# Router logits from four extra columns of the two projections, in place of transposed normalised rows

## The chip, the cores and the metric

The kernel runs on one core of a Trainium2 chip. Its time is device microseconds from launch to end, the median of several executions; less is better. The core has five engines that each run their own list of instructions in order: PE (TensorE, matrix products), DVE (VectorE), ACT (ScalarE), POOL (GpSimd) and SP (SyncE, here only an issuer of transfers). They hand work to one another by semaphores. An engine that waits holds up everything that stands behind the waiting instruction in its own list.

## The reference, cut to what matters

One transformer block on x of 8 batches by 512 tokens by 256: attention with 16 heads and a "line memory" beside it, a layer norm, a routed FFN with 4 experts of which each token takes 2, and a last layer norm.

```python
h = x + (seq_out + gated * mem_val) @ out_w.T + out_b
x1 = layernorm(h)                       # (h - mean) / sqrt(var + eps)
logits = x1 @ wr + br                   # wr is 256 x 4
topk_vals, topk_idx = top_k(logits, 2)
gates = softmax(topk_vals)
y_e = gelu(x1 @ w1[e] + b1[e]) @ w2[e] + b2[e]
out = layernorm(x1 + sum over the two chosen of gates * (y_sel - c_sel + c_sum))
```

`gated` is a mean over heads of a sigmoid of memory scores times a sigmoid of `x @ memg_w.T + memg_b` (16 columns, the gates of the memory). The logits are sums over the 256 columns of normalised rows.

## The kernel before

**Stages and steps.** A batch passes through three steps. In step i, part "ab" belongs to batch i (queries, the row maxima of its scores), part "c" to batch i-1 (values, lines, scores, exponentials, memory) and part "t" to batch i-2 (the attention output, output projection, layer norm, router logits, rank, scatter into the experts' slots). The order within a step is one list written out by hand, `stages_of_a_step()`, from which each engine takes the stages that it has a part in. Steps 0 and 1 are unrolled, steps 2 to 5 are two rounds of a loop, 6 to 8 are unrolled again. Step 0 has only part ab. The last batch's part t has no step of its own: `stages_of_the_tail()` gives each of its stages a place among the FFN's tiles, as (tile, point). The FFN takes 35 tiles of rows gathered from the slots, in the order of the experts.

**The path of the logits.** For each of the four blocks n of 128 tokens of a batch: `projection` n is `output_projection` on PE (L1464: two fp32 matmuls z x w_o into PSUM) and `residual` on DVE (L1907), which adds the product to `res`, the tile that already holds x plus the output bias. `layernorm` 0 to 3 on DVE make the mean and rs = 1/sqrt(var + eps), `normalise` n on ACT (L1098) makes x1 in place in `res`. Then `x1_rows` n on PE (`x1_to_rows`, two fp32 transposes at L1472) and ACT (L1126, PSUM to x1_t). `logits` on PE (`route`) waits for all four and runs 16 fp32 matmuls with 4 columns (L1481), and on DVE (`choose`, L1950 to L1974) adds b_r, ranks the four logits of each token and picks two. `gates` on ACT (L1162) makes the softmax. `rank` on PE (L1490, L1492) counts the tokens ahead of each, and on DVE (`place_rows`, L1980 to L1997) makes slot numbers. Eight indirect DMAs of POOL (`scatter`, L884) write the rows of `res`, with 4 columns behind their 256 for weight and token, into the slots.

In the list of a step x1_rows stand behind normalise 3 and scores 24 to 26, and logits stand behind scores 28 and gates 0; between them DVE has maxima 8 to 13. In the tail they stand at tiles 15 to 17, rank and scatter at tile 18.

**Around it.** `res` has two halves by the step's parity. `load_residual` on POOL (L875) fetches x_tok of a batch at the end of its step ab, when the scatter of the batch that used the half before is through (`scattered`); L913 then adds the output bias. `lines_in` n on PE (L1321, f16 in three passes, 64 and 208 columns) makes the line projections and, as the last 16 columns, the gates of the memory; `lines_out` n on ACT copies the 16 columns to gate_raw (L1135) and the rest to pts (L1136), and raises ln_done, which lines_in of the block after waits for. DVE adds the gates' bias at L2077.

**The row maxima.** PE makes scores with a causal mask (`maxima` n, L1406) into one of three PSUM banks, and DVE reduces each bank (L2008). PE's maxima n may start when DVE has read n-3. When all are through, PE transposes them (L1421), ACT makes a row of them, SP sends it to a row of the keys' tile (L668), and the scores (L1366) of the batch start.

**The head.** SP issues, one after another: inputs and constants, the first queries' rows, the loads of the rows with keys and queries (L682 to L686), load_x(2) (L599) and decays_out (L619). In step 0, PE runs queries 0 and 1 of batch 1, queries 2, maxima 0, queries 3 (L1286, six matmuls each), then the other maxima.

Of the kernel before, what the change touches and what calls it, by code (L numbers as in the profile page):

```python
# [26 lines left out]
COL_END = 1296  # L27
# [16 lines left out]
ROW = D + 4  # L44
# [13 lines left out]
def stages_of_a_step():  # L58
# [28 lines left out]
def stages_of_the_tail():  # L87
# [18 lines left out]
        (15, 0): [("x1_rows", 0), ("store", 0)], (15, 1): [("x1_rows", 1)],  # L106
        (16, 0): [("x1_rows", 2)], (16, 1): [("x1_rows", 3)],
        (17, 0): [("logits", 0)], (17, 1): [("gates", 0)],
        (18, 0): [("rank", 0)], (18, 1): [("late_table", 0), ("scatter", 0)],
        (19, 0): [("late_table", 1)], (19, 1): [("late_table", 2)], (20, 0): [("late_table", 3)], (20, 1): [("late_table", 4)],  # L110
        (21, 0): [("late_table", 5)],
# [66 lines left out]
def attention_and_ffn(nc, x_tok, x_tr, w_proj, qk_bias, v_bias, mem_bias, gate_bias, mem_scale, iter_mix, decay_logits, w_out,  # L178
                      out_bias, w_route, b_route, w_1, b_1, w_2, b_2, out):
    ctx = ExitStack()  # L180
    with ctx:
# [26 lines left out]
        arena_b = sb("arena_b", [P, 59552 // 4], F32)  # L208
# [11 lines left out]
        w_stage, _ = carve(arena_b, 0, (KC, COL_END), F32)  # L220
# [90 lines left out]
        w_o = sb("w_o", [P, KC, D], F32)  # L311
        w_r = sb("w_r", [P, KC, E], F32)
        b_r = sb("b_r", [P, E], F32)
        bias_parts = sb("bias_parts", [P, 2, D], BF16)
# [62 lines left out]
        for n in range(2):  # L377
# [8 lines left out]
        gate_raw = sb("gate_raw", [P, C, H], F32)  # L386
# [5 lines left out]
        x1_t = z_t  # L392
# [36 lines left out]
        small_tables_ready, small_tables_done, turned = map(sem, ("small_tables_ready", "small_tables_done", "turned"))  # L429
        small_in, w_in, w_rest_in, const_in, act_const, w_hi_done, dve_const, decay_set, decay_chain, tab_out, tab_in, rows_init = map(sem, (  # L430
# [20 lines left out]
        res_done, x1_done, x1_out_s, x1t_ready, x1t_done, lg_ready, lg_done = map(sem, (  # L451
            "res_done", "x1_done", "x1_out_s", "x1t_ready", "x1t_done", "lg_ready", "lg_done"))
# [29 lines left out]
        def run(mine, i, ab, c, t):  # L482
# [3 lines left out]
                     "first_rows": at == B, "load_w2": at == 0, "nothing": at == 1}  # L486
            for stage in ("o_tokens", "memory_gates", "z", "z_rows", "projection", "layernorm", "seed", "normalise", "x1_rows", "logits", "gates", "rank"):
                parts[stage] = t
# [103 lines left out]
        def _(sp):  # L592
# [18 lines left out]
            sp.dma_start(w_o[:, :, :], w_out).then_inc(const_in, 16)  # L611
# [84 lines left out]
            def step(i, par, ab, c, t):  # L696
# [1671 lines left out]
```

## Time and profile before

| | |
|---|---|
| median of 3 runs | 1018.24 us (1017.45 to 1020.08) |
| span of the profiled execution, first to last instruction | 1016.7 us |
| mean granted TensorE clock, of full speed | 0.963 |
| a middle step (2 to 7) | about 66 us |
| step 8 | 514 to 575 us |
| routed FFN with the last batch's part t, and the end | from 575 us on |

The profiled execution's own time is its span; it lies 1.5 us under the median of the runs. The profile is one execution, so sums are made on its rows and set against its span. A timeline row gives the start in us, the duration in us, the engine (PE matmul, PEld weight load, an engine's name with q for an issue of a transfer), the line, the operation, the tiles written and read, and how many instructions of one kind the row joins; in square brackets stands how long the engine had been idle and what released it. The ends of matmuls are modelled, and neighbours overlap, so what a matmul costs is read from the distance between starts.

### The profile page before, as it was taken

To read this page: it belongs to the slowest core of one execution; us is meant where nothing else is said; L and a number is where in the kernel's file an instruction comes from. 1 tells how busy PE (TensorE), PEld (TensorE's weight loads), DVE (VectorE), ACT (ScalarE), POOL (GpSimd) and SP (SyncE) were. 2 spreads that over 40 slices of the span, in tenths; PEclk is the share of its full clock that TensorE was granted. 3 is DMA by queue.
4 is the path that set the end of the run, shared out by engine and by line. 5 is a ranking of instruction groups with operands and counts; after the bars stand their busy time and mean duration, and the time that the engine had idled before them with its cause. 6 is when DMAs were issued, how large, how long until landed. Compare 5 with 4: busy or idle time off the path is not lost. (4 is left out here: it accounts for less than half of the span.)

```text
span 1016.7 us, 26592 instructions
## 1 busy us (share of the span) xinstructions
PE 918.7 (90%) x7976; PEld 671.6 (66%) x7977; DVE 733.4 (72%) x2689; ACT 594.7 (58%) x1357; POOL 430.7 (42%) x413
## 2 busy tenths in 40 slices
PE   3788999998999999999997988999999999999960
PEld 1244666656656666576664777888889978898850
DVE  5628789887898898889986678765654775555564
ACT  4147455564564555645556667676686756666663
POOL 7417144474273544734437624332223253232333
PEclk9779999999999999999999989999999999999985
DMA  4876203304124133040030632232233233233265
GB/s 151 254 205 153 57 23 95 96 26 139 52 68 122 43 95 96 23 146 22 27 142 21 243 135 41 44 53 44 44 52 71 39 85 54 46 51 50 44 187 181
DMA packets 60086, 89.48 MB, mean 88 GB/s; under 512 B 8636, under 2 KB 49488, under 8 KB 58928
## 3 DMA queue, kind: packets, MB, share of 16 engines
q1 hardware_dynamic: 44952, 61.80, 20.8%
q0 software_dynamic: 13728, 21.90, 11.4%
q10 hardware_dynamic: 1280, 4.19, 1.2%
q8 instruction: 68, 1.11, 0.5%
q14 instruction: 58, 0.48, 0.2%
HBM read 52.26 MB, written 35.47 MB: 86 GB/s over the span
## 5 line engine op out<-in xcount | busy, mean ns | idle before, releaser
L2008 DVE CUSTOM_DVE_ANT_0 junk<-sm,mask_ts 128x512 bf16<-128x512 f32 (+3 forms) x512 | 219.7, 486 | 60.4 <-PE sm L1406 58.8
L1146 ACT ACTIVATE arena_b<-st 128x512 f32<-128x512 f32 x320 | 180.3, 598 | 107.1 <-PE st L1368 106.0
L988 POOL DMA_INDIRECT sums<-arena_b x64 | 112.5, 1758 | 255.1 <-DVE arena_b L2242 245.0
L2204 DVE TENSOR_TENSOR arena_b<-arena_b 128x256 f16<-128x256 f32 (+1 forms) x280 | 116.6, 430 | 98.8 <-ACT arena_b L1222 96.5
L1366 PE MATMUL st<-arena_a 128*128 128x384 f16 (+3 forms) x512 | 126.4, 304 | 11.7 <-DMA arena_a<-max_row 7.6
L1406 PE MATMUL sm<-arena_a 128*128 128x512 f16 (+3 forms) x512 | 112.9, 309 | 12.6 <-DVE maxes L2008 5.0
L1557 PE MATMUL st<-arena_b,arena_a 128*128 128x256 f16 (+1 forms) x840 | 113.9, 273 | 6.4 <-DVE arena_b L1888 4.9
L1570 PE MATMUL pv<-arena_a,arena_b 128*128 x816 | 113.3, 276 | 0.0
L1557 PE MATMUL sm<-arena_b,arena_a 128*128 128x256 f16 (+1 forms) x840 | 110.5, 268 | 0.0
L1570 PE MATMUL sm<-arena_a,arena_b 128*128 x792 | 109.9, 275 | 0.0
L1218 ACT ACTIVATE arena_b<-sm,arena_b 128x256 f32<-128x256 f32 (+1 forms) x140 | 65.5, 468 | 66.1 <-PE sm L1557 50.0
L884 POOL DMA_INDIRECT slots<-res,slot_i x64 | 62.8, 981 | 89.8 <-DVE slot_i L1997 72.4
L1218 ACT ACTIVATE arena_b<-st,arena_b 128x256 f32<-128x256 f32 (+1 forms) x140 | 65.2, 466 | 60.3 <-PE st L1557 50.1
L1368 PE MATMUL st<-mask_st,ident_b 128*128 128x128 bf16 x512 | 95.2, 220 | 0.0
L1557 PEld LDWEIGHTS st<-arena_b,arena_a 128*128 x840 | 80.7, 99 | 18.6 <-issue 8.1
L1366 PEld LDWEIGHTS st<-arena_a 128*128 128x128 f16 x512 | 50.4, 98 | 63.5 <-ACT arena_b L1146 19.2
L1386 PE MATMUL pv<-arena_b 128*32 128x512 f32 (+3 forms) x1024 | 87.2, 441 | 0.0
L1570 PEld LDWEIGHTS pv<-arena_a,arena_b 128*128 128x128 f16 x816 | 80.1, 99 | 10.4 <-issue 0.2
L1557 PEld LDWEIGHTS sm<-arena_b,arena_a 128*128 x840 | 80.1, 98 | 9.5
L1570 PEld LDWEIGHTS sm<-arena_a,arena_b 128*128 128x128 f16 x792 | 77.0, 98 | 9.6
L1406 PEld LDWEIGHTS sm<-arena_a 128*128 128x128 f16 x512 | 41.8, 99 | 58.5 <-DVE maxes L2008 26.4
L1321 PE MATMUL ms<-arena_b 128*128 128x208 f16 (+2 forms) x576 | 72.5, 275 | 1.0 <-DVE zs L2090 0.8
(364 smaller groups left out, 1733.7 us busy)
## 6 DMA issues: line engine op xcount, KB each, us to landing
arena_b<-slots SPq DMA_DIRECT2D x32, 260.0 KB, 2.8
arena_a<-w SPq DMA_DIRECT2D x8, 1024.0 KB, 5.8
arena_b<-x_tr SPq DMA_DIRECT2D x8, 512.0 KB, 4.2
q_rows<-arena_b SPq DMA_DIRECT2D x32, 128.0 KB
k_rows<-arena_b SPq DMA_DIRECT2D x32, 128.0 KB
arena_a<-q_rows SPq DMA_DIRECT2D x32, 128.0 KB
arena_a<-k_rows SPq DMA_DIRECT2D x32, 128.0 KB
res<-x_tok POOLq DMA_DIRECT2D x8, 512.0 KB, 4.5
```

The costliest lines, as they stand in the source:

```text
L988: pool.indirect_dma_start(sums, bass.IndirectOffsetOnAxis(ap=token_now[:, 1 - par, m:m + 1], axis=0), y_out[1 - par][:, m, :], None, compu ...
L1146: act.activation(probs[:, q, :], st_ps[piece % 2][:, :], ACT.Exp, scale=SCORE_SCALE).then_inc(exp_done, 1)
L1218: act.activation(g_32[:, hc % 4, 0:rows], u_bank(hc)[:, 0:rows], ACT.Gelu, bias=b1_now[:, par, hc:hc + 1], scale=1.0 / W_SCALE).then_inc(g ...
L1321: last = pe.matmul(out, xs[b_par][:, kc, shift:shift + P], ws[:, kc, cols:cols + n_cols], start=start and kc == 0 and n == 0, stop=stop an ...
L1366: pe.matmul(out[:, at:at + width], ks[:, h % 2, h // 2, s * P:(s + 1) * P], qs[:, h // 2, s * P:T], start=m == 0, stop=False, skip_group_c ...
L1368: last = pe.matmul(out[:, at:at + P], ident_b[:, :], mask_st[:, :], start=False, stop=True, skip_group_check=True)
L1386: last = pe.matmul(out[32 * hl:32 * hl + 32, s * P:T], v_aug[:, s, 4 * g + hl, :], probs[:, slot, col:col + width], start=cls == 0, stop=c ...
L1406: last = pe.matmul(sm_ps[n % 3][:, at:at + width], qs[:, j, tile * P:(tile + 1) * P], ks[:, p, j, 0:width], start=m == 0, stop=True, skip_ ...
L1557: last = pe.matmul(u_bank(hc)[:, 0:rows_in_tile(t)], w_by_expert[:, up_expert, at:at + P], xs[par][:, kc, 0:rows_in_tile(t)], start=kc == ...
L1570: last = pe.matmul(y_ps[1 - par][:, m * D:(m + 1) * D], gs[1 - par][:, hc, m * P:(m + 1) * P], w_by_expert[:, down_expert, at + lo * CHUNK ...
L2008: last = dve.tensor_tensor_reduce(junk[:, n % 3, at:at + width], sm_ps[n % 3][:, at:at + width], mask_ts[:, T - width:T], 1.0, NEG, ALU.ad ...
L2204: dve.tensor_tensor(g_lo[par][:, hc, 0:rows], g_32[:, hc % 4, 0:rows], g_hi[par][:, hc, 0:rows], ALU.subtract).then_inc(hid_done, 1)
```

## The change

Mean and scale are taken out of the matrix product: x1 @ wr = rs * (h @ wc), where wc is wr with the mean of each of its columns taken off. And h @ wc splits into x @ wc, which becomes four more columns of lines_in (`COL_ROUTE`, 1296 to 1300, high and low f16 parts), and z @ (out_w.T @ wc), which becomes four more columns of w_o and so of the output projection. `res` carries both sums in its columns 256 to 259; choose multiplies them by rs.

Step 0 makes these weights in a new stage `router`: part 0 (mean of wr on PE, centred and split on DVE) stands ahead of queries 2, part 1 (out_w.T @ wc) behind maxima 5, part 2 (the biases) behind maxima 10. SP loads w_out in its other order and the output bias in columns (`router_weights_in`), in step 0 ahead of decays_out. PE's router 0 waits for both loads, and for one more memset of POOL.

x1_rows are gone on PE and ACT, route on PE, and the add of gate bias on DVE: the bias of gates and logits is one bf16 matmul of 20 columns at the end of lines_in, the gates go to sg directly. In the list, logits moves from behind scores 28 to behind scores 24, so choose on DVE comes ahead of maxima 8; gates moves to behind scores 26; rank stays. In the tail logits moves from (17, 0) to (15, 0), and gates, rank, scatter and the late tables two tiles up with it.

```diff
 # stages_of_a_step
-        ("late_maxima_rows", 0), ("queries", 2), ("layernorm", 3), ("maxima", 0), ("queries", 3), ("load_w2", 0), ("scores", 18),
+        ("late_maxima_rows", 0), ("router", 0), ("queries", 2), ("layernorm", 3), ("maxima", 0), ("queries", 3), ("load_w2", 0), ("scores", 18),
...
-        ("values", 4), ("normalise", 0), ("maxima", 4), ("normalise", 1), ("normalise", 2), ("maxima", 5), ("scores", 22),
-        ("scores", 23), ("first_weights", 1), ("maxima", 6), ("maxima", 7), ("normalise", 3), ("x1_rows", 0), ("scores", 24),
-        ("x1_rows", 1), ("values", 5), ("maxima", 8), ("maxima", 9), ("scores", 25), ("maxima", 10), ("scores", 26), ("x1_rows", 2),
-        ("x1_rows", 3), ("first_weights", 2), ("scores", 27), ("maxima", 11), ("maxima", 12), ("maxima", 13), ("scores", 28),
-        ("gates", 0), ("logits", 0), ("values", 6), ("scores", 29), ("scores", 30), ("maxima", 14), ("memory", 0), ("memory", 1),
+        ("values", 4), ("normalise", 0), ("maxima", 4), ("normalise", 1), ("normalise", 2), ("maxima", 5), ("router", 1), ("scores", 22),
+        ("scores", 23), ("first_weights", 1), ("maxima", 6), ("maxima", 7), ("normalise", 3), ("scores", 24),
+        ("logits", 0), ("values", 5), ("maxima", 8), ("maxima", 9), ("scores", 25), ("maxima", 10), ("scores", 26), ("router", 2), ("gates", 0),
+        ("first_weights", 2), ("scores", 27), ("maxima", 11), ("maxima", 12), ("maxima", 13), ("scores", 28),
+        ("values", 6), ("scores", 29), ("scores", 30), ("maxima", 14), ("memory", 0), ("memory", 1),
 # SP
+            def router_weights_in():
+                sp.dma_start(w_o_by_out, w_out_by_out).then_inc(router_in, 16)
+                sp.dma_start(out_b_cols[:, :], out_bias_cols).then_inc(router_in, 16)
...
                 if ab and not later(i, 1):
+                    router_weights_in()
                     decays_out()
 # POOL, scatter
                 pool.wait_ge(routed, n_of(i - 1))
+                pool.wait_ge(x1_done, n_of(4 * (i - 1)))
 # ACT, lines_out
                     if n == 0 and later(i, 2):
                         act.wait_ge(sq_done, n_of(b))
-                        act.wait_ge(memarg_done, n_of(b))
+                        act.wait_ge(memexp_done, n_of(b))
                     act.wait_ge(ln_ready, n_of(4 * b + n + 1))
                     bank = ms_ps[1]
-                    act.activation(gate_raw[:, place_of(n), :], bank[:, 256:256 + H], ACT.Copy, scale=1.0 / W_SCALE)
+                    if n == 0:
+                        act.wait_ge(res_in[1 - par], n_of(16 * half(b) + 16))
+                    act.activation(sg[:, 1, :].rearrange("p (h c) -> p h c", c=C)[:, :, place_of(n)], bank[:, ROUTE_AT:ROUTE_AT + H], ACT.Copy,
+                                   scale=1.0 / W_SCALE)
+                    act.activation(res_of[1 - par][:, n, D:DE], bank[:, ROUTE_AT + H:ROUTE_AT + ROUTE_COLS], ACT.Copy, scale=1.0 / W_SCALE)
 # PE, lines_in
+                    if n == 0 and not later(i, 2):
+                        pe.wait_ge(router_done, 3)
+                        pe.wait_ge(route_parts_done, 5)
                     project(out[:, 0:64], 1 - par, COL_W1, 64, 1 + n * P, True)
-                    last = project(out[:, 64:272], 1 - par, COL_LN, 208, 2 + n * P, False)
-                    last.then_inc(ln_ready, 1)
+                    project(out[:, 64:276], 1 - par, COL_LN, 212, 2 + n * P, False, False)
+                    pe.matmul(out[:, ROUTE_AT:ROUTE_AT + ROUTE_COLS], three_rows[:, :], route_parts[:, :], start=False, stop=True,
+                              skip_group_check=True).then_inc(ln_ready, 1)
 # PE, output_projection
-                        last = pe.matmul(out[:, 0:D], z_t[:, n, kc, :], w_o[:, kc, :], start=kc == 0, stop=kc == KC - 1)
+                        last = pe.matmul(out[:, 0:DE], z_t[:, n, kc, :], w_o[:, kc, :], start=kc == 0, stop=kc == KC - 1)
 # PE, in place of x1_to_rows and route
+                def router(part):
+                    out = st_ps[1]
+                    if part == 0:
+                        pe.wait_ge(router_in, 32)
+                        pe.wait_ge(route_set, 21)
+                        for kc in range(KC):
+                            last = pe.matmul(out[:, 0:E], one_of_d[:, 0:1].broadcast_to([P, P]), w_r[:, kc, :], start=kc == 0, stop=kc == KC - 1,
+                                             skip_group_check=True)
+                    elif part == 1:
+                        pe.wait_ge(router_done, 1)
...
+                    else:
+                        pe.wait_ge(router_done, 4)
...
 # DVE
+            def router(part):
+                dve.wait_ge(router_ready, part + 1)
+                if part == 0:
...
+                elif part == 1:
+                    dve.tensor_copy(w_o[:, :, D:DE], st_ps[1][:, 8:8 + KC * E].rearrange("p (k e) -> p k e", e=E)).then_inc(router_done, 1)
+                else:
+                    dve.tensor_scalar(route_bias[:, 0:H], gate_b[:, :], W_SCALE, None, ALU.mult).then_inc(router_done, 1)
+                    dve.tensor_scalar(route_bias[:, H:ROUTE_COLS], st_ps[1][:, 16:16 + E], W_SCALE, None, ALU.mult).then_inc(router_done, 1)
+                    dve.wait_ge(router_done, 6)
+                    parts_of(route_parts, route_bias, route_parts_done, 0)
 # DVE, residual and choose
-                    dve.tensor_tensor(res[:, n, 0:D], ms_bank(i, n)[:, 0:D], res[:, n, 0:D], ALU.add).then_inc(y_done, 1)
+                    dve.tensor_tensor(res[:, n, :], ms_bank(i, n)[:, 0:DE], res[:, n, :], ALU.add).then_inc(y_done, 1)
...
-                    dve.wait_ge(lg_ready, n_of(b + 1))
-                    dve.tensor_tensor(lg[:, :, :], ms_bank(i, 0)[:, 0:C * E].rearrange("p (n e) -> p n e", e=E),
-                                      b_r[:, :].unsqueeze(1).broadcast_to([P, C, E]), ALU.add).then_inc(lg_done, 1)
+                    r_chain(dve.tensor_tensor(lg[:, :, :], res[:, :, D:DE], rs[:, 1, :].unsqueeze(2).broadcast_to([P, C, E]), ALU.mult))
+                    r_wait()
+                    dve.tensor_tensor(lg[:, :, :], lg[:, :, :], b_r[:, :].unsqueeze(1).broadcast_to([P, C, E]), ALU.add).then_inc(lg_done, 1)
```

## Rows read from the trace of the kernel before

**Rows 1.** The page, section 1: busy us, share of the span, instructions, of each engine.

```profile
PE 918.7 (90%) x7976; PEld 671.6 (66%) x7977; DVE 733.4 (72%) x2689; ACT 594.7 (58%) x1357; POOL 430.7 (42%) x413
```

**Rows 2.** Busy time by stretch: stretch, length, busy us (instructions) by engine, PEclk, DMA share, GB/s.

```profile
184.00:250.10 66.10, 64.46 (x561) 41.10 (x557) 56.86 (x218) 37.09 (x84) 33.24 (x33) 1.00 0.28 82
...
514.00:575.00 61.00, 54.75 (x493) 35.77 (x490) 46.85 (x154) 36.21 (x81) 31.61 (x29) 1.00 0.31 109
575.00:830.00 255.00, 243.75 (x2183) 213.84 (x2182) 169.83 (x570) 178.00 (x401) 90.44 (x56) 0.98 0.34 72
```

**Rows 3.** Chain of waits, tail, 775 to 787 us: start us, us, what.

```profile
779.07 0.22 PE ms L1472 x2
...
784.52 1.68 PE ms L1481 x16
```

**Rows 4.** Timeline of PE in the tail: start us, us, engine, line, operation, tiles, form, count.

```profile
797.01 0.24 PE L1492 MATMUL ms<-taken,ones_b 128*128 128x16 bf16 x4
```

**Rows 5.** Chain of waits, tail, 826 to 840 us.

```profile
835.53 0.66 PE ms L1299 x4
836.19 1.28 PE st L1557 x6
```

**Rows 6.** Timeline of DVE, step 2, maxima 7 to 14; in brackets idle time and releaser.

```profile
162.11 0.08 DVE L2008 DVE_READ_ACCUMULATOR2_ANT maxes<- 128x1 f32 x1
162.55 0.56 DVE L2008 CUSTOM_DVE_ANT_0 junk<-sm,mask_ts 128x384 bf16<-128x384 f32 x1 [0.36 <-PE sm L1406]
...
163.25 0.42 DVE L2008 CUSTOM_DVE_ANT_0 junk<-sm,mask_ts 128x256 bf16<-128x256 f32 x1
...
167.18 0.18 DVE L1950 TENSOR_TENSOR lg<-ms,b_r 128x16 f32<-128x16 f32 x1 [0.47 <-PE ms L1481]
...
169.61 0.42 DVE L2008 CUSTOM_DVE_ANT_0 junk<-sm,mask_ts 128x256 bf16<-128x256 f32 x1
```

**Rows 7.** Timeline of PE, step 2, the same stretch.

```profile
164.11 0.97 PE L1406 MATMUL sm<-arena_a 128*128 128x512 f16 x5
...
165.25 1.90 PE L1481 MATMUL ms<-w_r,z_t 128*128 128x4 f32 x16
167.07 1.06 PE L1386 MATMUL pv<-arena_b 128*32 128x512 f32 x8
```

**Rows 8.** Timeline, lines_out of steps 1, 3, 5: ACT, POOL and PE.

```profile
68.98 0.22 ACT L1135 ACTIVATE gate_raw<-ms 128x16 f32<-128x16 f32 x1
...
70.75 1.41 POOL L913 TENSOR_TENSOR res<-res,out_b 128x256 f32<-128x256 f32 x2 [4.70 <-DMA res<-x_tok]
...
195.88 0.21 ACT L1135 ACTIVATE gate_raw<-ms 128x16 f32<-128x16 f32 x1
195.95 0.42 ACT L1136 ACTIVATE pts<-ms 128x256 f32<-128x256 f32 x1
...
196.62 2.96 POOL L913 TENSOR_TENSOR res<-res,out_b 128x256 f32<-128x256 f32 x4 [3.73 <-DMA res<-x_tok]
...
196.76 0.87 PE L1321 MATMUL ms<-arena_b 128*128 128x64 f16 x12
...
331.70 0.21 ACT L1135 ACTIVATE gate_raw<-ms 128x16 f32<-128x16 f32 x1
...
333.64 1.58 POOL L913 TENSOR_TENSOR res<-res,out_b 128x256 f32<-128x256 f32 x2 [3.79 <-DMA res<-x_tok]
```

**Rows 9.** Timeline of PE, step 0.

```profile
28.58 1.47 PE L1286 MATMUL ms<-arena_b 128*128 128x512 f16 x6 [0.27 <-DVE arena_b L1676]
33.83 0.55 PE L1406 MATMUL sm<-arena_a 128*128 128x512 f16 x1 [3.78 <-DMA arena_a<-k_rows]
34.17 2.77 PE L1286 MATMUL ms<-arena_b 128*128 128x512 f16 x6
```

**Rows 10.** Timeline of SP's queue, step 0.

```profile
36.02 0.43 SPq L619 DMA_DIRECT2D decay_rows<-o_t  x1
```

**Rows 11.** DMA issues, 0 to 40 us: tiles, engine, operation, count, KB each, median us to landing.

```profile
w_o<-w_out SPq DMA_DIRECT2D x1, 256.0 KB, 4.0
...
decay_rows<-o_t SPq DMA_DIRECT2D x1, 24.0 KB, 4.0
```

**Rows 12.** Timeline of PE, end of step 0.

```profile
51.42 0.60 PE L1421 MATMUL sm<-ident,maxes 128*16 128x128 f32 x2 [1.40 <-DVE maxes L2008]
...
55.40 0.61 PE L1366 MATMUL st<-arena_a 128*128 128x512 f16 x1 [2.95 <-DMA arena_a<-max_row]
```

More of the change, by code:

```diff
@@ L26 @@
 COL_QK, COL_VM, COL_W1, COL_LN = 0, 512, 1024, 1088
-COL_END = 1296
+COL_ROUTE = 1296
+COL_END = 1300
+DE = D + 4
 LN_EPS = 1e-5
@@ L105, in stages_of_the_tail @@
         (14, 0): [("normalise", 0), ("normalise", 1)], (14, 1): [("normalise", 2), ("normalise", 3)],
[L106 to L111, printed above, removed]
+        (15, 0): [("logits", 0), ("store", 0)], (15, 1): [("gates", 0)],
+        (16, 0): [("rank", 0)], (16, 1): [("late_table", 0), ("scatter", 0)],
+        (17, 0): [("late_table", 1)], (17, 1): [("late_table", 2)], (18, 0): [("late_table", 3)], (18, 1): [("late_table", 4)],
+        (19, 0): [("late_table", 5)],
     }
@@ L485, in run @@
             parts = {"late_maxima": c, "late_maxima_rows": c, "maxima": ab, "maxima_rows": ab, "queries": ab and at != B - 1, "split": ab and at not in (0, B - 1), "tables": at == 0, "turn": at == 1, "first_weights": at == B, "first_expert": at == B - 1,
-                     "first_rows": at == B, "load_w2": at == 0, "nothing": at == 1}
-            for stage in ("o_tokens", "memory_gates", "z", "z_rows", "projection", "layernorm", "seed", "normalise", "x1_rows", "logits", "gates", "rank"):
+                     "first_rows": at == B, "load_w2": at == 0, "nothing": at == 1, "router": at == 0}
+            for stage in ("o_tokens", "memory_gates", "z", "z_rows", "projection", "layernorm", "seed", "normalise", "logits", "gates", "rank"):
                 parts[stage] = t
@@ L1185, in step @@
                 if isinstance(i, int) and i == B + 1:
-                    return {"weights": weights, "z_rows": z_rows, "seed": seed, "normalise": normalise, "x1_rows": x1_rows, "gates": gate_exps,
+                    return {"weights": weights, "z_rows": z_rows, "seed": seed, "normalise": normalise, "gates": gate_exps,
                             "last_memory_gates": lambda _: memory_gates(i - 2)}
                 run({"first_weights": weights, "load_w2": load_w2, "nothing": c_out_of_psum, "split": split_next, "values_in": values_in, "seed": seed, "normalise": normalise,
-                     "queries": lambda m: queries(i + 1, m), "tables": small_tables, "turn": turn, "z_rows": z_rows, "x1_rows": x1_rows, "lines_in": lines_out,
+                     "queries": lambda m: queries(i + 1, m), "tables": small_tables, "turn": turn, "z_rows": z_rows, "lines_in": lines_out,
                      "scores": exps, "values": o_out, "gates": gate_exps, "maxima_rows": lambda _: maxima_rows(i, 0), "late_maxima_rows": lambda _: maxima_rows(i - 1, 1),
@@ L1335, in values_in @@
                     project(out[:, :], 1 - par, COL_VM, 512, 2 + n * P, True, False)
-                    pe.matmul(out[:, D:2 * D], three_rows[:, :], bias_parts[:, 0, :], start=False, stop=True, skip_group_check=True).then_inc(vm_ready, 1)
+                    pe.matmul(out[:, D:2 * D], three_rows[:, :], bias_parts[:, :], start=False, stop=True, skip_group_check=True).then_inc(vm_ready, 1)
                 def lines_in(n):
@@ L1463, in output_projection @@
                     for kc in range(KC):
-                        last = pe.matmul(out[:, 0:D], z_t[:, n, kc, :], w_o[:, kc, :], start=kc == 0, stop=kc == KC - 1)
+                        last = pe.matmul(out[:, 0:DE], z_t[:, n, kc, :], w_o[:, kc, :], start=kc == 0, stop=kc == KC - 1)
                     last.then_inc(op_ready, 1)
-                def x1_to_rows(n):
-                    b, res = i - 2, res_of[par]
-                    pe.wait_ge(x1_done, n_of(4 * b + n + 1))
-                    out = bank(n % 2, x1t_done, 4 * b + n + 1)
-                    for kc in range(KC):
-                        last = pe.transpose(out[:, kc * P:(kc + 1) * P], res[:, n, kc * P:(kc + 1) * P], ident[:, :])
-                    last.then_inc(x1t_ready, 1)
@@ L1508, in step @@
                 if isinstance(i, int) and i == B + 1:
-                    return {"z_rows": z_to_rows, "projection": output_projection, "x1_rows": x1_to_rows, "logits": route, "rank": rank,
+                    return {"z_rows": z_to_rows, "projection": output_projection, "rank": rank,
                             "o_tokens": o_to_tokens}
                 run({"nothing": expert_of_nothing, "queries": next_queries, "tables": small_tables, "values_in": values_in, "lines_in": lines_in, "z_rows": z_to_rows,
-                     "projection": output_projection, "x1_rows": x1_to_rows, "logits": route, "rank": rank, "scores": scores,
+                     "projection": output_projection, "router": router, "rank": rank, "scores": scores,
                      "values": values, "memory": memory, "o_tokens": o_to_tokens, "first_rows": lambda _: rows_of(0, 0),
@@ L1524, in _ @@
             for kc in range(KC):
-                last = pe.matmul(pv_ps[:, 0:D], v_b[:, kc:kc + 1].broadcast_to([P, P]), w_o[:, kc, :], start=kc == 0, stop=kc == KC - 1)
+                last = pe.matmul(pv_ps[:, 0:D], v_b[:, kc:kc + 1].broadcast_to([P, P]), w_o[:, kc, 0:D], start=kc == 0, stop=kc == KC - 1)
             last.then_inc(bias_ready, 1)
@@ L2121, in step @@
                             "o_tokens": o_out, "z": z, "last_memory_scores": lambda _: memory_scores(i - 2), "last_gates": lambda _: gates(i - 2), "early_table": early_table, "late_table": late_table}
-                run({"first_weights": weights, "first_expert": first_expert,
+                run({"first_weights": weights, "first_expert": first_expert, "router": router,
                      "queries": lambda m: queries(i + 1, m), "projection": residual,
```

96 lines of the change are left out of this document (50 added, 46 removed).

## The prediction

> **What bounds the kernel now.** I read four views, from the whole to the edge of each edit. The page's first section says which engine is busiest: PE, nine tenths of the span [rows 1]. An average over unlike stages decides nothing, so the second view is busy time by stage [rows 2]. In a middle step (184 to 250.1 us) PE works 64.46 of 66.10 us and DVE 56.86, so PE is the bound and DVE is close behind it. In step 8 (514 to 575) PE works only 54.75 of 61 us: there it waits for others. In the routed part (575 to 830) it works 243.75 of 255. So a microsecond of PE work that goes is worth a microsecond only in the middle steps and in the tail, and in a middle step only where DVE can follow. The third view is the timeline of single engines about each edited stage: it shows whether the next instruction waits for the work that goes. The fourth is the chain of waits in the tail.
>
> The span of the profiled execution is 1016.7 us. The median of the runs is 1018.24, 1.5 above it. I add differences to the median. About 0.3%, 3 us, is what a measurement can tell from no change.
>
> **PE work removed.** For each batch, 16 route matmuls of L1481 and 8 transposes of L1472 go. In the tail both stand on the chain of waits [rows 3]: 1.68 us for the 16, and 0.22 for each of the four pairs, so 1.68 + 4 x 0.22 = 2.56 us. In return four matmuls with at most 20 columns, four more columns in lines_in, and four more in the projection are issued. The nearest row for the narrow matmuls is L1492, four of them in 0.24 us with the end of the last one [rows 4], so 0.1 to 0.2; the four more columns I put at 0.05. Net per batch: -2.56 + 0.2 = about -2.35.
>
> **The tail (batch 7).** There the removed work is on the chain itself [rows 3], so it shortens by 2.35, and by 2.5 with a wait of DVE for L1481 that also goes. The stall about the scatter stays. The scatters hold up a scatter-add on POOL, and PE gets its next rows only at 835.53 and runs six matmuls in 1.28 us instead of 0.66 [rows 5]. All this sits at tile 18, the change puts it two tiles earlier, and nothing in it is shortened. I take -2.5; the stall could close (-4) or cost as much again at its new place (+4).
>
> **Steps 2 to 7: choose goes ahead of maxima 8.** This is where I expect most of the gain to be lost. Now DVE finishes maxima 7 at about 162.19, waits 0.36, runs 8 to 13, waits 0.47 for L1481, chooses from 167.18 to 169.6, and goes on with maxima 14 [rows 6]. Afterwards it runs choose directly after maxima 7: 2.43 us by these rows, plus 0.2 for one more small operation, so 162.11 + 2.63 = 164.74, and maxima 8 is read by 165.44 (0.70 from 162.55 to 163.25 now). There are three banks for the maxima, so PE's maxima 11 needs maxima 8 read. PE now begins 11 to 13 at 164.11 [rows 7], and without the 0.22 x 4 of transposes it would be there at about 163.2. It waits 2.2 us, until 165.44. Then 11 follows, 12 and 13 wait in turn for the reads of 9 (166.13) and 10 (166.74), and with the rest of 13 and scores 28 (0.6; 11 to 28 together take 1.14 now, until L1481 at 165.25) values 6 begins at about 167.4, where it is at 167.07 now [rows 7]. PE has lost its 2.35 and a third of a microsecond besides. With 0.1 for lines_in that is +0.4 a step, six times: **+2.4**. From below, DVE's idle pieces beside this stretch (0.36 and 0.47 [rows 6]) are about what DVE can give back, -0.8 a step, -5 in all; from above, twice the value taken, +5. In step 8 PE waits anyhow [rows 2]: I take 0.
>
> **Lines_out(0) waits for the residual rows.** The change lets ACT write four columns into the tile that the load of x_tok fills, so ACT waits for that load, and pts, which PE's lines_in(1) needs, is queued behind it. When the rows have landed is seen from L913 on POOL, which waits for them. Step 1: they are there at 70.75, and ACT comes at 68.98, so 1.77 late. Step 3: 196.62 against 195.88, 0.74 late [rows 8]. The other steps read in the same way give no lateness in 2 and 4, and 1.94 (333.64 against 331.70 [rows 8]), 1.2, 0.8 and 0.85 in 5 to 8. PE has a slack of about 0.4 before lines_in(1): pts ends at 196.37 and PE starts at 196.76 [rows 8]. So 1.4 in step 1 and 0.33 + 1.57 + 0.85 + 0.45 + 0.48 = 3.7 in the others: **+5.1**. It recurs, because the load is started by eight scatters and their landing, after rank, which isn't moved. The additional copy is cheap: two such instructions of ACT start 0.07 us apart [rows 8]. Bounds: 0, if other idle time takes it up, and +8.
>
> **The head.** The new stage router 0 is placed on PE before queries 2, and waits for two loads that SP issues only after load_x(2). Now queries 2 begins at 28.58, maxima 0 at 33.83 (it waits 3.78 for keys), queries 3 at 34.17, ending at 36.94 [rows 9]. SP issues decay_rows behind load_x(2) at 36.02 [rows 10], and that is the place of the first new load; the second comes 0.43 later. It can't be earlier: SP issues the loads of rows and load_x(2) until then. The nearest row for 256 KB is the load of w_o: 4.0 us to landing; the 24 KB that SP now issues in this place took 4.0 too [rows 11]. So PE may go on at about 36.45 + 4.0 = 40.5. Router 0 takes 0.4 by the price of L1481, queries 2 then 2.77 and not 1.47, since six matmuls after an idle stretch took 2.77 [rows 9], maxima 0 another 0.3, queries 3 again 2.77: it ends at 46.7 instead of 36.94, **+9.8**. If both run as fast as the first did, it is +7.2; with a landing 1.5 us later, +11.3.
> The Trainium skill has a shorter price for the load, in DMA: Bandwidth & Descriptors, section "Anatomy of one DMA — SWDGE (gpsimd) path": about 2.0 us and the bytes at 436 GB/s, which gives 2.6 us for 256 KB as an estimate where this trace's row for w_o has 4.0; by it the head would cost about 1.5 less.
> Nothing hides this. Behind queries 3 come DVE's maxima, without a break, until PE's transposition of them at 51.42, and the first scores wait for the maxima to come back, at 55.40 [rows 12]. Step 1 begins behind these scores. Also, routers 1 and 2 put eight small chained operations into this row of maxima. The nearest row is L1950, 0.18 us for 16 columns [rows 6]; with 0.02 to hand on that is 8 x 0.2 = **+1.6** (0.8 if they overlap as neighbours on one engine do, 2.9 with as much wait again).
>
> **Small edits.** POOL's new wait for x1_done and its new memset: x1_done is raised a stage before the gates that POOL waits for anyway. ACT's wait for memexp_done is for its own earlier work. The gate add on DVE (one per batch) goes, and 260 columns in the residual add replace 256: under 0.3 us a batch on an engine that here waits for PE. All 0.
>
> **The sum.** 9.8 + 1.6 + 5.1 + 2.4 - 2.5 = +16.4, so 1018.24 + 16.4 = 1034.6.
>
> **The rivals.**
> 1. Not slower: choose is absorbed. If DVE takes choose in its idle time, so that PE's maxima 11 does not wait, each of six steps really shortens by 2.35, -14. For it: PE's 64.46 of 66.10 [rows 2]. Against it: the three banks, and DVE without a break about maxima 7. It decides at maxima 11: PE ready at 163.2 and DVE's read at 165.44. Then 9.8 + 1.6 + 5.1 - 14 - 2.5 = 0, 1018; with no stall of lines_out 1013. Chance 0.16.
> 2. The head costs nothing: PE has slack there that the timeline doesn't show me, or the weights land before 33.8. For it: PE waits for keys until 33.83 [rows 9]. Against it: SP's place for the loads is after that. 16.4 - 11.4 = +5, 1023. Chance 0.14.
> 3. More waits than the sum has: the stall of lines_out at its upper bound (+8), the steps at +5, the head at +14: with -2.5 that is +24.5, 1043. Speaking for it is that PE after an idle stretch needs 2.77 us for the work of 1.47 [rows 9]; against it, that the steps' new wait of 2.2 is shorter than those of the head. Chance 0.12.
> 4. The change doesn't relieve PE in the tail, or makes the scatter's stall worse at tile 16: +4 instead of -2.5, 1041. For it: the stall is there [rows 5]; against it, rows for the tile after it are asked for with the same lead. Chance 0.08.
> The forecast has 0.50.
>
> **How the numbers follow.** Forecast, 3 and 4 lie at 1027 to 1043, 2 near 1023, 1 at 1013 to 1018. The range of 1016 to 1043 leaves out the lower half of 1 and the ends of 3. Faster by over 0.3% is the half of case 1 with no stalls and a shorter head: 0.12. Within 0.3% is the rest of it with a part of 2: 0.11. Slower has the rest, 0.77.
>
> **What would show it.** In the head: PE idle from about 30 to 40.5 before queries 2, and everything to the first scores 11 us later. In a middle step: a wait of about 2 us before maxima 11 for DVE, and a step as long as before. At lines_out(0): ACT idle on res<-x_tok in steps 1, 3, 5 to 8. In the tail: L1481 and L1472 gone, the tiles with the route 2.5 us shorter. The prediction is wrong if the middle steps shorten by 2 us each, or if step 1 begins when it did.

## The result and the profile after

The changed kernel takes 1065.73 us in the median of 4 runs (1063.16 to 1070.91), the kernel before 1019.16 beside it; the ratio is 1.047, 95% interval 1.044 to 1.050. It is slower by some 47 us, nearly three times what the sum said.

The page of the profile after, its span and first section, answers to [rows 1]:

```profile
span 1065.2 us, 26269 instructions
...
PE 921.8 (87%) x7836; PEld 658.2 (62%) x7837; DVE 756.5 (71%) x2700; ACT 590.7 (55%) x1357; POOL 434.6 (41%) x414
```

PE is busy 3 us more than before although work was taken from it, and the span is 48.5 us longer. So most of the time is waiting, and some is PE working at a lower clock (0.936 in the mean, 0.963 before). The view to read first is where the waits stand. Both kernels transpose the maxima twice a step (L1421 before, L1435 after), the late maxima of the batch before and then those of their own batch, and PE runs its stages in one order. So the starts of these 16 transpositions cut both traces into like stretches. The first part of a step ends at its late transposition, the second part at its last:

```
before  51.42  89.17 115.99 151.43 181.12 217.54 247.25 287.99 317.69 353.88 383.57 419.31 448.75 483.03 512.20 546.48
after   59.58  97.64 125.83 161.43 195.83 232.23 267.07 309.40 344.85 381.88 416.92 454.08 488.80 524.45 558.86 594.48
```

| stretch | forecast | after less before, us |
|---|---|---|
| head, to the first transposition | +11.4 | +8.2 |
| first parts of steps 1 to 8 (8 stretches, lines_out in each) | +5.1 | 297.85 - 290.84 = +7.0 |
| second part of step 1 | 0 | +1.4 |
| second parts of steps 2 to 7 (6 stretches, choose in each) | +2.4 | 208.9 - 177.4 = +31.5 |
| step 8, from its transposition to rank | 0 | +3.6 |
| from there to PE's last product | -2.5 | -2.9 |

The six stretches with choose are the answer to two thirds of the 48.5. Three lines of the waits of after (engine, line, what it waited for, us in total, times, longest) name the places of the others too:

```profile
PE sm L1420 <- DVE maxes L2058: 37.8, 23, 5.2
...
PE st L1488 <- DMA out_b_cols<-out_bias_cols: 9.7, 1, 9.7
...
ACT sg L1143 <- DMA res<-x_tok: 8.2, 6, 3.0
```

DVE's maxima, the loads of router 0, the load of x_tok: all three waits of the prediction are there, and only the first is far from its size. Choose in step 3 of after, on DVE (timeline; the counterpart of [rows 6]):

```profile
242.92 0.17 DVE L1999 TENSOR_TENSOR lg<-res,rs 128x16 f32<-128x16 f32 x1
243.13 1.30 DVE L2001 TENSOR_TENSOR lg<-lg,b_r 128x16 f32<-128x16 f32 x1
244.46 0.18 DVE L2005 TENSOR_TENSOR beaten<-lg 128x12 f32<-128x12 f32 x1
244.55 1.13 DVE L2006 TENSOR_TENSOR beaten<-lg 128x12 f32<-128x12 f32 x1
...
245.83 1.36 DVE L2006 TENSOR_TENSOR beaten<-lg 128x4 f32<-128x4 f32 x1
...
248.86 0.56 DVE L2058 CUSTOM_DVE_ANT_0 junk<-sm,mask_ts 128x384 bf16<-128x384 f32 x1
```

and POOL in the same microseconds, its last outer products of the batch:

```profile
242.99 1.40 POOL L968 TENSOR_TENSOR outer<-outer 128x576 f32<-128x576 f32 x1
244.47 1.18 POOL L965 TENSOR_TENSOR outer<-outer,delta 128x576 f32<-128x576 f32 x1
245.74 1.44 POOL L968 TENSOR_TENSOR outer<-outer 128x576 f32<-128x576 f32 x1
```

Three of choose's small operations last 1.13 to 1.36 us, their neighbours that read 16 columns or fewer 0.15 to 0.18. Each long one ends within 0.05 us of the end of a POOL product: 243.13 + 1.30 = 244.43 and 242.99 + 1.40 = 244.39; 245.68 and 245.65; 247.19 and 247.18. The short ones mostly fall where POOL is between two products or DVE has got in first. This suggests that a DVE operation that reads two tiles of SBUF, the on-chip memory, is held while POOL is in an operation that reads there; the experiments call it the theory of the port, a way into SBUF that both would share. From its first operation to the next maxima choose takes 5.9 us; before it was 2.43 [rows 6]. PE waits behind it at maxima 11, where the forecast has 2.2 us:

```profile
249.69 1.91 PE L1420 MATMUL sm<-arena_a 128*128 128x512 f16 x5 [5.18 <-DVE maxes L2058]
```

In the windows (the last figures are granted clock, DMA share and GB/s, as in [rows 2]) the clock falls after this wait: PE has worked 2.37 of 7.6 us, and then runs 3 us at 0.50, the lower of its two levels. Five matmuls take 1.91 us where they took 0.97 [rows 7]. Step 3 adds up so, against before: 5.2 us of waiting, 2.2 by the clock (from the end of the wait to the end of the values product 4.34 us, before 2.14 without the route), less 2.3 of work that is gone, is +5.1.

```profile
242.00:249.60 7.60, 2.37 (x25) 1.25 (x17) 7.33 (x30) 2.94 (x7) 4.94 (x4) 0.84 0.54 163
249.60:252.60 3.00, 2.82 (x13) 1.08 (x17) 3.00 (x15) 0.24 (x1) 0.00 (x0) 0.50 0.34 116
```

The head went as described (timeline of PE, the counterpart of [rows 9], then the two loads with their landing):

```profile
37.75 1.01 PE L1488 MATMUL st<-w_r,one_of_d 128*128 128x4 f32 x4 [9.69 <-DMA out_b_cols<-out_bias_cols]
38.62 2.72 PE L1296 MATMUL ms<-arena_b 128*128 128x512 f16 x6
...
41.56 1.84 PE L1296 MATMUL ms<-arena_b 128*128 128x512 f16 x6
...
59.58 0.60 PE L1435 MATMUL sm<-ident,maxes 128*16 128x128 f32 x2 [1.40 <-DVE maxes L2058]
```

```profile
t<-w_out_by_out SPq DMA_DIRECT2D x1, 256.0 KB, 4.3
...
out_b_cols<-out_bias_cols SPq DMA_DIRECT2D x1, 1.0 KB, 4.3
```

### The profile page after: what moved, and what is told of

Read it like the earlier page. It is cut to its first block and busy times, and to the rows that moved or that the text cites. A ratio compares the mean times of both kernels' runs of the same rounds, so it can differ in the third digit from the quotient of the medians.

```text
span 1065.2 us, 26269 instructions
## 1 busy us (share of the span) xinstructions
PE 921.8 (87%) x7836; PEld 658.2 (62%) x7837; DVE 756.5 (71%) x2700; ACT 590.7 (55%) x1357; POOL 434.6 (41%) x414
## 5 line engine op out<-in xcount | busy, mean ns | idle before, releaser
L1420 PE MATMUL sm<-arena_a 128*128 128x512 f16 (+3 forms) x512 | 117.1, 317 | 42.8 <-DVE maxes L2058 37.8
L1380 PE MATMUL st<-arena_a 128*128 128x384 f16 (+3 forms) x512 | 129.9, 311 | 15.9 <-ACT arena_b L1156 8.8
L1382 PE MATMUL st<-mask_st,ident_b 128*128 128x128 bf16 x512 | 97.7, 224 | 0.0
L1400 PE MATMUL pv<-arena_b 128*32 128x512 f32 (+3 forms) x1024 | 91.7, 459 | 0.0
L1331 PE MATMUL ms<-arena_b 128*128 128x212 f16 (+2 forms) x576 | 74.9, 278 | 6.2 <-ACT pts L1146 5.9
```

The lines of the kernel that those rows point to most:

```text
L1331: last = pe.matmul(out, xs[b_par][:, kc, shift:shift + P], ws[:, kc, cols:cols + n_cols], start=start and kc == 0 and n == 0, stop=stop an ...
L1380: pe.matmul(out[:, at:at + width], ks[:, h % 2, h // 2, s * P:(s + 1) * P], qs[:, h // 2, s * P:T], start=m == 0, stop=False, skip_group_c ...
L1382: last = pe.matmul(out[:, at:at + P], ident_b[:, :], mask_st[:, :], start=False, stop=True, skip_group_check=True)
L1400: last = pe.matmul(out[32 * hl:32 * hl + 32, s * P:T], v_aug[:, s, 4 * g + hl, :], probs[:, slot, col:col + width], start=cls == 0, stop=c ...
L1420: last = pe.matmul(sm_ps[n % 3][:, at:at + width], qs[:, j, tile * P:(tile + 1) * P], ks[:, p, j, 0:width], start=m == 0, stop=True, skip_ ...
```

## The experiments

All but e7 and e8 are made from the changed kernel. The second parts of steps 2 to 7 take 29.2 to 29.7 us before and 34.4 to 35.5 after.

**e1: choose back to its old place in the steps.**

```diff
-        ("logits", 0), ("values", 5), ("maxima", 8), ("maxima", 9), ("scores", 25), ("maxima", 10), ("scores", 26), ("router", 2), ("gates", 0),
+        ("values", 5), ("maxima", 8), ("maxima", 9), ("scores", 25), ("maxima", 10), ("scores", 26), ("router", 2),
...
-        ("values", 6), ("scores", 29), ("scores", 30), ("maxima", 14), ("memory", 0), ("memory", 1),
+        ("gates", 0), ("logits", 0), ("values", 6), ("scores", 29), ("scores", 30), ("maxima", 14), ("memory", 0), ("memory", 1),
```

> The changed kernel, with logits and gates back behind scores 28 in the step list (the tail as changed). If choose's new place costs what the marks show (5.2 us in each of six steps, 3.5 in step 8), 1065.7 - 35 = about 1031. If PE, freed of transposes and route matmuls, also sets the pace there, up to 2.3 us a step more, down to about 1015. If the steps are longer for another reason (a longer lines_in, wider rows), no more than 5 us less: over 1060.

Measured: 1025.09 us (1.0063 of before, 1.0041 to 1.0086), 40.6 less than the changed kernel. The second parts are 28.2 to 28.9 us: 6.4 less than after in the mean, and 1.1 less than before (1.3 in steps 2 to 6, 0.3 in step 7). So choose's new place is where the time went. The removed PE work, 2.35 a step, does not come back whole: PE now waits for DVE's maxima behind choose, and DVE is full there. In a window of e1's step 3 with choose in it DVE works 13.28 of 14.00 us (second line; the first is from the timeline of PE).

```profile
253.46 0.39 PE L1420 MATMUL sm<-arena_a 128*128 128x384 f16 x2 [0.76 <-DVE maxes L2058]
...
244.00:258.00 14.00, 13.13 (x125) 9.26 (x124) 13.28 (x64) 5.93 (x12) 3.64 (x4) 1.00 0.45 139
```

**e2: choose stays, POOL's last four products read nothing.**

```diff
-  seen = chain(pool.tensor_tensor(outer[:, :, dst, :], outer[:, :, before_it, :],
-                                  delta[:, :].unsqueeze(2).broadcast_to([P, H, NL * NL]), ALU.mult))
...
+  seen = chain(pool.memset(outer[:, :, dst, :], 0.0))
...
-  left = pool.tensor_tensor(outer[:, :, dst, :], outer[:, :, dst, :], outer[:, :, own, :], ALU.add)
...
+  left = pool.memset(outer[:, :, dst, 0:1], 0.0)
```

> The changed kernel, choose still ahead of maxima 8, but POOL's last four outer products of each batch (two inputs each) replaced by writes of zeros that read nothing; this leaves out the sums carried from block to block of the memory. Theory of the port: choose's three long instructions fall from 1.1 to 1.4 us to 0.2, choose takes 2.6 us instead of 5.9, PE waits some 2 us instead of 5.2 before maxima 11, a step is 4 to 5 us shorter, the time 1036 to 1045. Rival (choose is long by its own chain of semaphores, or its place alone costs the time): choose stays at 5.9, the time falls by under 3, over 1062.

Measured: 1041.27 us, 24.5 less. Choose on DVE in step 3 (the same list, the same semaphores, the same place):

```profile
242.95 0.17 DVE L2000 TENSOR_TENSOR lg<-res,rs 128x16 f32<-128x16 f32 x1
243.16 0.17 DVE L2002 TENSOR_TENSOR lg<-lg,b_r 128x16 f32<-128x16 f32 x1
...
243.77 0.16 DVE L2007 TENSOR_TENSOR beaten<-lg 128x4 f32<-128x4 f32 x1
...
245.59 0.56 DVE L2059 CUSTOM_DVE_ANT_0 junk<-sm,mask_ts 128x384 bf16<-128x384 f32 x1
```

It takes 2.6 us, and PE waits as the sum had it, 1.88 where 2.2 was worked out (timeline of PE):

```profile
246.42 0.39 PE L1421 MATMUL sm<-arena_a 128*128 128x512 f16 x1 [1.88 <-DVE maxes L2059]
...
248.90 1.94 PE L1401 MATMUL pv<-arena_b 128*32 128x512 f32 x8
```

So three of the six microseconds are POOL's. But the second part of step 3 is 31.7 and not 30.1: after the wait the values product takes 1.94 us where it takes 1.06 [rows 7], and the window from the wait on has a granted clock of 0.66 (first line; the second is the beginning of the same stretch in step 4, with the same wait of 1.88 ahead of it):

```profile
246.30:250.80 4.50, 3.86 (x18) 1.10 (x19) 3.35 (x18) 0.60 (x1) 0.00 (x0) 0.66 0.53 174
...
319.70:322.00 2.30, 1.69 (x13) 0.79 (x17) 2.30 (x11) 0.07 (x1) 0.00 (x0) 1.00 0.53 167
```

In step 4 the clock stayed at 1.00 through the whole second part, and this one of the six is 30.16 us, 0.46 over before, where the prediction worked out 0.4. The other five have 0.95 in the mean. The rest, 1.5 us in step 3, is the clock, which the sum hadn't.

**e3: router 0 behind maxima 2.**

```diff
-        ("late_maxima_rows", 0), ("router", 0), ("queries", 2), ("layernorm", 3), ("maxima", 0), ("queries", 3), ("load_w2", 0), ("scores", 18),
-        ("scores", 19), ("maxima", 1), ("maxima", 2), ("first_weights", 0), ("values", 3), ("scores", 20), ("maxima", 3), ("scores", 21),
+        ("late_maxima_rows", 0), ("queries", 2), ("layernorm", 3), ("maxima", 0), ("queries", 3), ("load_w2", 0), ("scores", 18),
+        ("scores", 19), ("maxima", 1), ("maxima", 2), ("router", 0), ("first_weights", 0), ("values", 3), ("scores", 20), ("maxima", 3), ("scores", 21),
```

> The changed kernel, with router 0 moved from ahead of queries 2 to behind maxima 2 in the list of step 0. If PE's wait for the two loads is what makes the head longer, the first transposition of the maxima comes about 8 us earlier (51 to 52 instead of 59.6) and the time is 1056 to 1058. If the wait only covers other late work (keys, constants), it moves and the time falls by less than 3.

Measured: 1068.62 us (1061.02 to 1073.06), nothing gained. The wait moved with the stage: PE still idles 9.63 us at router 0, now until 46.36,

```profile
46.36 1.02 PE L1488 MATMUL st<-w_r,one_of_d 128*128 128x4 f32 x4 [9.63 <-DMA out_b_cols<-out_bias_cols]
```

and the loads now run beside the 4 MB of w_2 that ACT issues behind queries 3, at 36.3 to 40.9 us where SP's are issued at 36.8 and 37.3. One KB took 9.1 us to land in this profile, 4.3 in that of after:

```profile
out_b_cols<-out_bias_cols SPq DMA_DIRECT2D x1, 1.0 KB, 9.1
```

**e4: lines_out waits for the scatter, not for the load that follows it.**

```diff
   pool.wait_ge(scattered, n_of(128 * (i - 1)))
...
+  pool.wait_ge(half_free, n_of(i))
...
+  pool.memset(free_mark[:, :], 0.0).then_inc(half_free, 1)
   load_residual(i, par)
...
-  act.wait_ge(res_in[1 - par], n_of(16 * half(b) + 16))
+  act.wait_ge(half_free, n_of(i))
```

> The changed kernel; lines_out of block 0 waits for a mark of POOL's that the scatter of the half's former batch is through, and not for the load of x_tok into it. If the wait for the load is on the path, its 2.5 us in step 1 and 0.6 to 1.0 in steps 5 to 8 go, and perhaps as much again behind them: 1059 to 1062. If it is covered by later waits in the step, within 2 us of 1065.7.

Measured: 1066.01 us (ratio to before 1.045 to 1.054): no gain in the median. In the trace the wait is gone and the first parts sum to 291.1 us, 6.8 less and as before the change; its second parts are 2.9 longer in sum, and step 8's stretch is 1.0 longer. The span of this profile is 4.3 less than after's. By itself it stays unclear; it is one of the three moves of e5.

**e6: all routers behind the transposition, where PE waits for the row of maxima anyway.**

```diff
-        ("scores", 34), ("scores", 35), ("memory", 3), ("memory", 4), ("scores", 36), ("scores", 37), ("maxima_rows", 0), ("memory", 5),
+        ("scores", 34), ("scores", 35), ("memory", 3), ("memory", 4), ("scores", 36), ("scores", 37), ("maxima_rows", 0), ("router", 0), ("router", 1), ("router", 2), ("memory", 5),
...
+                    if part == 2:
+                        pe.wait_ge(router_done, 6)
```

> The changed kernel with only the three routers moved behind the transposition of the maxima of step 0. If PE's wait for the two loads is what lengthened the head and the wait was still there in e3, because there the loads stood in line with those of w_2, PE now has no wait of 9 us, the transposition is at about 51 to 54 us, and the time 8 to 10 us less: 1055 to 1058. If something else holds the head, over 1062.

Measured: 1052.76 us (1051.0 to 1061.39), 13 less where 8 to 10 were expected. PE has no wait for the loads, and the transposition is at 48.54. The head starts at different times in different runs (PE is let go by POOL's split of x between 22.7 and 28.1 us), so it is read from there to the transposition: 25.9 us before, 36.8 after, 34.8 in e3, 25.8 in e6. At its place in the changed kernel the new stage cost 10.9.

**e7 and e8: the suspected cost put into the kernel before.** POOL gets more work behind its outer products, where choose used to run undisturbed: three operations that read two operands (e7, below), or six of `pool.memset(held[:, :], 0.0)` in their stead, which only write (e8).

```diff
                     left.then_inc(outer_done, 1)
+                    for _ in range(3):
+                        pool.wait_ge(pool_chain, n_of(seen))
...
+                        seen = chain(pool.tensor_tensor(held[:, 0:512], mask_ts[:, :], mask_ts[:, :], ALU.add))
```

> The kernel before, with three more operations of POOL behind each batch's outer products, each reading two tiles, some 1.2 us each, into a tile that is free by then: choose at its old place then falls on them. Theory of the port: two to four of choose's operations with two inputs in SBUF last 0.5 to 1.3 us instead of 0.2, choose takes 4.5 to 6 us instead of 2.4, and the step 1 to 4 us more. Rival (POOL doesn't matter to choose): choose 2.4, same time.

> The kernel before, with six more operations of POOL behind the outer products that only write, together as long as those of e7. If a POOL operation that reads nothing doesn't hold up DVE, choose takes 2.4 us and the time is that of the kernel before within 3 us; if any long POOL operation does, choose is as long as in e7.

Measured: e7 1025.27 us (1.0067, 1.0041 to 1.0094), e8 1016.99 (0.9982, 0.9951 to 1.0012). In e7 one comparison is held to the end of POOL's second added operation, and a tensor_scalar to that of the third; choose takes 3.9 us where it took 2.6 in this step before, and the second parts are 30.2 to 31.0 us, 0.95 more in the mean (timelines of DVE and, last line, POOL; step 3):

```profile
235.05 0.18 DVE L1962 TENSOR_TENSOR beaten<-lg 128x12 f32<-128x12 f32 x1
235.14 1.02 DVE L1963 TENSOR_TENSOR beaten<-lg 128x12 f32<-128x12 f32 x1
...
236.76 0.65 DVE L1967 TENSOR_SCALAR taken<-place 128x16 bf16<-128x16 f32 x1
...
233.91 3.47 POOL L964 TENSOR_TENSOR t<-mask_ts 128x512 f32<-128x512 f32 x3
```

In e8 the same comparison takes 0.16 us while POOL writes. Two tensor_scalars are held all the same, 0.47 us and, at the end of the row, 0.80, so that choose's last operation ends 3.2 us after its first began and not 2.5; the second parts are as before (177.4 in sum):

```profile
236.27 0.16 DVE L1963 TENSOR_TENSOR beaten<-lg 128x12 f32<-128x12 f32 x1
...
238.41 0.80 DVE L1980 TENSOR_SCALAR token<-token 128x4 f32<-128x4 f32 x1
...
235.02 5.02 POOL L964 MEMSET t<- 128x768 f32 x6
```

Of e7's expectation less than the low end came: in most steps one operation with two inputs held, and a tensor_scalar, choose under the 4.5 us expected, and 0.95 us a step where 1 to 4 were. Of e8's, the comparisons and the time came; that POOL's writes hold up nothing did not.

**e5: three moves together** (e1, e4 and e6).

> The changed kernel with three moves together: logits and gates behind scores 28 (as in e1), routers 0, 1 and 2 behind the transposition of the maxima of step 0, where PE and DVE wait for the row of maxima, and lines_out's wait for the scatter's mark (as in e4). From e1's 1025.1: the head gives back 8 to 10, lines_out 4 to 8: 1007 to 1013, faster than the kernel before. If the head's and lines_out's waits only move, 1022 to 1026.

Measured: 1008.14 us (1005.99 to 1009.24), 0.990 of the kernel before (0.987 to 0.994), within what was expected. Choose at its old place, the routers where PE waits anyway, and no wait for the load: so placed, the idea gains 1%, and what the changed kernel lost, it lost by its placing and that one wait.

**e9: e5 with the last batch's stages at their old tiles.**

> e5 with logits, gates, rank, scatter and late tables of the last batch at their old tiles (17, 17, 18, 18, 19 to 21). If the tail's gain is the removed PE work alone, and the place of the scatter is worth nothing, the same as e5 within 1 us in the stretch from step 8's rank to the last product of PE (414.0 in e5, 417.95 in the kernel before). If the place is worth the gain, 416 to 418.

Measured: 1007.67 us (1004.2 to 1012.19); from step 8's rank to PE's last product 413.3 us, e5 414.0, before 417.95. The place of the scatter is worth nothing that shows: this stretch is 413 to 416 us in all the profiles with the change, 417 to 418 in those without. The removed work is left to explain the gain; it wasn't tried by itself.

**e10: e5 with choose two maxima earlier.**

```diff
-        ("first_weights", 2), ("scores", 27), ("maxima", 11), ("maxima", 12), ("maxima", 13), ("scores", 28),
-        ("gates", 0), ("logits", 0), ("values", 6), ("scores", 29), ("scores", 30), ("maxima", 14), ("memory", 0), ("memory", 1),
+        ("first_weights", 2), ("scores", 27), ("maxima", 11), ("gates", 0), ("logits", 0), ("maxima", 12), ("maxima", 13), ("scores", 28),
+        ("values", 6), ("scores", 29), ("scores", 30), ("maxima", 14), ("memory", 0), ("memory", 1),
```

> e5 with logits and gates two maxima earlier, behind maxima 11 and not behind 13 and scores 28. Theory of the port: choose then starts as POOL's last outer product begins (in e1's third step at 245.3, POOL's runs from 245.51 to 246.93), so that one operation with two inputs in SBUF is held some 1.3 us and choose takes 4.0 us instead of 2.9; DVE is without a break here, so the stretch from one transposition of the maxima to the next is 29.5 to 29.8 us instead of 28.4, and the time 1014 to 1018. Rival (the place ahead of the maxima is what costs, not POOL): choose 2.9, the stretch 28.4 to 28.8, the time within 3 of e5's.

Measured: 1028.39 us, 20 more than e5, and missed by 10. The part about POOL held: one operation lasts 1.42 us, until the end of POOL's last product, and choose takes 4.0. But the second parts are 30.0 to 32.0, for another reason: gates is ahead of exponentials in ACT's list now, and waits for choose. PE then waits 2.64 us for ACT. Four of the six parts also have a granted clock of 0.95 and take 31.9 to 32.0 us; the two that stay at 1.00 take 30.3 and 30.0 (timelines of DVE, POOL, ACT, PE in one of these two):

```profile
228.87 0.18 DVE L2010 TENSOR_TENSOR lg<-res,rs 128x16 f32<-128x16 f32 x1
229.07 1.42 DVE L2012 TENSOR_TENSOR lg<-lg,b_r 128x16 f32<-128x16 f32 x1
...
229.05 1.41 POOL L970 TENSOR_TENSOR outer<-outer 128x576 f32<-128x576 f32 x1
...
232.38 0.21 ACT L1181 ACTIVATE gk<-gk 128x4 f32<-128x4 f32 x1 [3.89 <-DVE gk L2029]
...
233.19 0.39 PE L1389 MATMUL st<-arena_a 128*128 128x512 f16 x1 [2.64 <-ACT arena_b L1165]
```

## Why the prediction was wrong

The step that failed is "Steps 2 to 7: choose goes ahead of maxima 8". It took choose's duration from its old place, "2.43 us by these rows", and its upper bound was twice the value taken, +5 where 31.5 came. At the new place choose falls on POOL's outer products, and three operations are held to their ends: e2 takes those products away and choose is 2.6 us, e7 puts such work under the old place and choose grows there. So the steps came out longer by more than any of the rivals had, and neither of the two signs came by which the prediction wanted to be known as wrong. The trace of before had shown it. In step 8, where POOL was late, one of choose's operations on DVE lasts 1.18 us, until POOL's product has ended. That product, with 1.41 us in the other steps, lasts 2.47 here: it began 0.02 us behind a DVE operation of 1.23 us that reads two operands (L1670), and so was held itself (timelines of DVE and POOL, before):

```profile
560.60 1.23 DVE L1670 SCALAR_TENSOR_TENSOR arena_a<-arena_a 128x1024 f16<-128x1024 f32 x1 [2.55 <-ACT arena_a L1059]
...
561.94 1.18 DVE L1955 TENSOR_TENSOR beaten<-lg 128x12 f32<-128x12 f32 x1
...
560.62 2.47 POOL L956 TENSOR_TENSOR outer<-outer 128x576 f32<-128x576 f32 x1
```

The Trainium skill has the rule, in SBUF — State Buffer, section "Who interferes with whom": GpSimd shares a pair of SBUF ports with VectorE, whoever comes first holds it for its whole instruction, and a DVE instruction with two SBUF inputs contends with a GpSimd instruction that reads SBUF but not with one that only writes. For operations with two inputs the traces agree on both halves: 1.13 to 1.36 us under reading products, 0.16 under writes in e8. The rule would have asked for one more view, POOL's timeline under the new place.

- Within this step the rest was right: with POOL quiet, PE's wait was 1.88 for 2.2, and the stretch in which the clock held was 0.46 over before for 0.4. What e2 also showed is the clock's 1.5 us after the wait; the prediction had weighed that only for the head, in rival 3, and there thought the steps' wait too short for it. Of the 5.2 us a step, some 3.1 go with POOL's products (34.84 less 31.7 in step 3), the rest is the place and the clock.
- Rival 1 is excluded. PE waits at maxima 11 even with POOL quiet, and at the old place (e1) a step gains 1.1 of 2.35 in the mean, DVE being full.
- The head: +11.4 forecast, 10.9 from like point to like point; the profiled run of after began 2.8 early, which leaves 8.2 in the table. Rival 2 is excluded. The 256 KB landed 4.3 us after issue, near the row's 4.0. The prediction's shorter price from the Trainium skill (DMA: Bandwidth & Descriptors, section "Anatomy of one DMA — SWDGE (gpsimd) path"), an estimate of 2.6 us by a fit for transfers that GpSimd issues, was too short for this one of SP's, while SP's 32 loads of 260 KB from the slots land in 2.7 (median).
- Lines_out: +5.1 forecast, +7.0 measured, with ACT's wait in steps 1, 3 and 5 to 8 as foretold. PE's own wait for pts is 5.9 us, in steps 1 and 5 to 8. By steps the agreement is partly luck: step 1's first part is only 0.3 longer for 1.4, and 1.6 of the 7.0 stand in step 4, where nothing waits for the load. e4 and e5 have their first parts back at 291.1 and 289.3; with the wait they sum to 294.5 (e2) to 299.8 (e3).
- Rival 3 has the direction, but not the sizes: +8, +5 and +14 for lines_out, the steps and the head, where 7.0, 31.5 and 10.9 came.
- The tail: -2.5 forecast, -2.9 measured. Rival 4 is excluded, by e9 too.
- Step 8: 0 forecast, +3.6 measured; there the row of choose is 6.6 us long, and PE waits for ACT's exponentials 6.04, since gates stands ahead of them. With POOL quiet (e2) choose takes 2.7 us there, PE's wait is 1.16 and the stretch 19.5 us, 1.7 under before; but e2 also ends POOL's own products sooner, so the share of choose alone is not shown.
- Step 1's second part: 0 forecast, +1.4 measured, and no choose is in it. It is 28.1 to 28.2 us in after, e1, e5 and e6 and 26.8 in before, e2 and e4; the cause stays open.

## What to carry to other kernels

Duration belongs to a place: before an instruction is moved, look at what the engine that shares its ports does at the new place, and read from the trace an instance of the same line where the two met. A stage that is removed from the busiest engine gives back only what the second engine leaves: here 1.1 of 2.35 us. And a new stage goes where its engines wait anyway (e6), not where its text reads well.

## What the runs showed of the hardware

- A DVE operation that takes 0.16 us alone and reads two tiles of SBUF lasted until the POOL product under way had ended, up to 1.37 us in after and 1.42 in e10; in after three of choose's were held so in each of steps 2 to 8. The other way round, a POOL product of 1.41 us lasted 2.47 behind such an operation of DVE (before, step 8).
- Some tensor_scalars on DVE, with one input, were held too: 0.65 us under POOL's reads in e7, 1.12 in steps 7 and 8 of after, and 0.47 and 0.80 in e8, where POOL only wrote. Why these and not others is open.
- After the same PE wait of 1.88 us the granted clock was 0.66 in step 3 and 1.00 in step 4 (e2).
- A load of 1 KB took 4.3 us to land behind 768 KB that SP had issued in the microsecond before it, and 9.1 with 4 MB more issued by ACT at the same time (e3).
